# Reordered engine schedules, half-tile waits and more warming matmuls in an eight-layer gated-attention kernel

### Which function is being tuned?

```python
x = x + tanh(g_xattn[0]) * L0_xattn(layernorm(x), ctx, Wq, Wk, Wv, Wo)   # keys/values from ctx and latents, 32 heads of 128, 4 KV heads
x = x + tanh(g_ffn[0])   * L0_ffn(layernorm(x), ...)                     # bf16 input, dynamic quantization, SwiGLU, 256 wide
x = x + tanh(g_xattn[1]) * L1_xattn(layernorm(x), ctx, ctx, pos, mask, ...)  # rotary, mask, 32 heads, 8 KV heads
x = x + tanh(g_ffn[1])   * L1_ffn(layernorm(x), ...)                     # base + routed LoRA, 8 experts of rank 64
x = x + tanh(g_xattn[2]) * L2_xattn(layernorm(x), ctx, ...)              # 16 heads of 96, 4 KV heads
x = x + tanh(g_ffn[2])   * L2_ffn(layernorm(x), ...)                     # base + top-2 LoRA, rank 16
x = x + tanh(g_xattn[3]) * L3_xattn(layernorm(x), ctx, ctx)              # autocorrelation by Fourier transform, top-8 lags
x = x + tanh(g_ffn[3])   * L3_ffn(layernorm(x), ...)                     # SwiGLU, 1376 wide
```

### What was edited?

The lists of steps of every stage are rewritten: each list has the same work, with `hi` and `lo` and some of the other steps in other places. `WARM` steps are added: five in `START` (one of them waits for the identity's load), and others in `FEED0`, `FEED1` and `MIX`; some of the present ones have another length. A new function `by_halves` does the three passes of the first product of a stage (queries of group 0, `LORA1`, `ROUTE2`, `GATE3:0`): it waits for the first half of the weight tile, does the hi by hi passes of its rows, and waits for the second half only ahead of the rows that need it; the pass with the weights' remainder comes before the pass with the latents' remainder.

```diff
--- before.py
+++ after.py
@@ -284,36 +284,38 @@
 
 
 
-START = """LN:a0 TURN:a0 hi GATES hi lo SPREAD:a0 lo TURN:ctx hi SPREAD:ctx hi lo hi"""
-HEAD = ("""lo hi QUERIES:0:0 VALUES:0:0 hi hi lo lo hi VALUES:0:1 lo hi lo KEYS:0:0 hi hi lo lo lo lo KEYS:0:1
-    QTURN:0:0 hi""",
-        """BLANK QUERIES:1:0 lo lo hi hi QROPE:0 lo QROPE:1 QUERIES:1:1 hi QTURN:1:0""",
-        """lo SPREAD:a2 QUERIES:2:0 VALUES:2:0 VALUES:2:1 hi hi hi lo lo lo hi lo KEYS:2:0 KEYS:2:1 hi hi QTURN:2:0 lo""")
-BODY = ("""lo hi q lo w s o t n v hi hi hi hi x lo lo""",
-        """hi lo q w s lo n o r t hi lo v lo hi hi""",
-        """lo q w hi s lo n o t v hi""")
-TAIL = ("""lo QUERIES:0:7 hi ROPE PTURN:0:5 SCORES:0:6 WO:0:4 lo hi hi SCALE:0:6 QTURN:0:7 lo PV:0:5 PTURN:0:6 hi
-    SCORES:0:7 SCALE:0:7 WO:0:5 lo hi lo lo lo hi PV:0:6 lo KEYS:1:0 hi lo PTURN:0:7 hi WO:0:6 lo PV:0:7 hi hi
-    lo lo VALUES:1:0 WO:0:7 hi""",
-        """PTURN:1:5 SCORES:1:6 QTURN:1:7 WO:1:4 lo lo SCALE:1:6 hi PV:1:5 hi SCORES:1:7 PTURN:1:6 lo hi WO:1:5
-    SCALE:1:7 PV:1:6 lo lo PTURN:1:7 hi PV:1:7 lo WO:1:6 hi WO:1:7 lo hi hi""",
-        """lo QUERIES:2:3 hi SCORES:2:2 PTURN:2:1 QTURN:2:3 WO:2:0 lo hi SCALE:2:2 lo hi PV:2:1 PTURN:2:2 hi SCORES:2:3
-    lo lo SCALE:2:3 PV:2:2 WO:2:1 hi lo hi PTURN:2:3 lo WO:2:2 PV:2:3 hi lo WO:2:3 hi hi lo hi""")
+START = """WARM:q1:3:9 LN:a0 WARM:o:2:25 TURN:a0 hi WARM:q1:9:10 lo hi lo TURN:ctx GATES WARM:o:3:28 WARM:q1:10:11 SPREAD:a0
+    SPREAD:ctx hi hi lo hi lo lo"""
+HEAD = ("""hi lo QUERIES:0:0 VALUES:0:0 hi VALUES:0:1 hi lo lo hi lo hi lo KEYS:0:0 KEYS:0:1 hi QTURN:0:0 lo""",
+        """QUERIES:1:0 QUERIES:1:1 hi BLANK hi QROPE:0 lo lo QROPE:1 QTURN:1:0 hi hi""",
+        """lo SPREAD:a2 hi QUERIES:2:0 lo lo VALUES:2:0 VALUES:2:1 lo hi hi hi hi lo KEYS:2:0 lo KEYS:2:1 lo QTURN:2:0 hi""")
+BODY = ("""hi hi hi lo q w s o lo t n hi lo lo v hi x lo""",
+        """lo hi q w s o lo n r hi t lo v lo hi hi""",
+        """hi lo q o lo w hi s t v n""")
+TAIL = ("""hi QUERIES:0:7 hi ROPE lo hi hi SCORES:0:6 PTURN:0:5 lo WO:0:4 SCALE:0:6 QTURN:0:7 PV:0:5 PTURN:0:6 hi lo hi
+    SCORES:0:7 lo lo lo SCALE:0:7 WO:0:5 hi lo PV:0:6 hi lo KEYS:1:0 hi hi PTURN:0:7 WO:0:6 lo lo hi lo hi PV:0:7
+    VALUES:1:0 WO:0:7 lo hi lo""",
+        """PTURN:1:5 SCORES:1:6 WO:1:4 SCALE:1:6 lo QTURN:1:7 lo PV:1:5 PTURN:1:6 SCORES:1:7 WO:1:5 SCALE:1:7 PV:1:6 PTURN:1:7 hi
+    lo PV:1:7 WO:1:6 hi WO:1:7 hi lo""",
+        """QUERIES:2:3 hi SCORES:2:2 QTURN:2:3 lo PTURN:2:1 hi hi SCALE:2:2 WO:2:0 lo PV:2:1 PTURN:2:2 SCORES:2:3 lo hi hi
+    SCALE:2:3 lo PV:2:2 lo WO:2:1 PTURN:2:3 hi lo WO:2:2 lo PV:2:3 hi hi lo WO:2:3 lo lo hi""")
 BESIDE = """- - MASK HOT - -"""
-FEED0 = """lo OUT:0 LN:f0 VALUES:1:1 hi KEYS:1:1 hi hi hi lo WARM:p:11:0 QUANT0 lo QTURN0:0 lo QTURN0:1 KROPE:0 lo
-    GATE0 QUANT0I WARM:p:15:1 hi hi KTURN:0 QTURN0:2 hi hi KROPE:1 lo hi DOWN0 KTURN:1 hi LN:a1 TURN:a1 lo hi"""
-FEED1 = """OUT:1 LN:f1 lo WARM:v:11:3 TURN:f1 lo MEAN1 LORA1 hi lo ROUTE1 SCORE1 COEF1 hi hi lo BASE1 hi HTURN1 BASE1LO
-    lo lo hi UP1 hi ADD1 WARM:v:14:4 hi LN:a2 hi lo TURN:a2 lo lo"""
-FEED2 = """OUT:2 CONTEXT3 BIAS2 LN:f2 TURN:f2 lo ROUTE2 BASE2 lo HTURN2 BASE2LO ADD2 WARM:v:15:5"""
-MIX = """hi hi LN:a3 lo hi hi FORWARD3 hi WARM:v:7:6 hi INVERSE3 lo lo LAGS3 WARM:v:28:7 lo lo lo WTURN3 MIX3 RESULT3
-    WARM:v:5:8"""
-FEED3 = """LN:f3 TURN:f3 GATE3:0 hi lo GATE3:1 hi lo GATE3:2 HTURN3:0 hi hi hi hi lo lo lo lo GATE3:3 HTURN3:1 hi
-    GATE3:4 hi lo lo hi hi HTURN3:2 GATE3:5 lo HTURN3:3 lo DOWN3:0 HTURN3:4 DOWN3:1 HTURN3:5 ADD3 DOWN3:2"""
+FEED0 = """hi OUT:0 VALUES:1:1 hi lo LN:f0 hi hi QUANT0 lo lo KEYS:1:1 WARM:p:11:0 QTURN0:0 KROPE:0 QTURN0:1 lo hi lo GATE0
+    QUANT0I hi WARM:p:15:1 hi KTURN:0 KROPE:1 QTURN0:2 WARM:t:5:21 lo hi DOWN0 WARM:v:5:30 hi KTURN:1 LN:a1 TURN:a1 hi hi"""
+FEED1 = """hi lo WARM:p:1:24 WARM:o:4:29 lo OUT:1 LN:f1 TURN:f1 hi hi lo WARM:v:3:3 hi WARM:v:5:32 MEAN1 LORA1 hi lo ROUTE1 hi hi
+    SCORE1 COEF1 lo BASE1 hi lo HTURN1 BASE1LO UP1 lo hi lo hi WARM:v:15:4 ADD1 hi LN:a2 lo TURN:a2"""
+FEED2 = """hi hi OUT:2 LN:f2 CONTEXT3 TURN:f2 lo ROUTE2 BASE2 lo BASE2LO hi HTURN2 BIAS2 hi ADD2 WARM:v:13:5 hi"""
+MIX = """hi LN:a3 lo FORWARD3 WARM:v:7:6 INVERSE3 hi WARM:v:3:31 lo WARM:v:27:7 LAGS3 WTURN3 WARM:p:5:23 lo lo MIX3 hi lo lo lo
+    WARM:v:3:27 RESULT3 WARM:v:7:8"""
+FEED3 = """LN:f3 TURN:f3 GATE3:0 hi lo GATE3:1 hi HTURN3:0 lo hi lo hi lo GATE3:2 hi HTURN3:1 lo hi GATE3:3 hi hi lo GATE3:4 lo
+    HTURN3:2 lo hi hi GATE3:5 HTURN3:3 DOWN3:0 lo lo HTURN3:4 DOWN3:1 HTURN3:5 DOWN3:2 ADD3"""
 
 
 def step_of(word):
 
     kind, *rest = word.split(":")
+    if kind == "WARM":
+        return (kind, rest[0], int(rest[1]), int(rest[2]))
     return (kind, *(int(r) if r.isdigit() else r if r == "ctx" or len(r) == 1 else (r[0], int(r[1])) for r in rest))
 
 
@@ -572,6 +574,28 @@
                 pe.wait_ge(act_done, at("act", ("HI", i, 1), "hi"))
                 return splitv[i % SPLIT_SLOTS], at("dve", ("LO", i, 1), "lo")
 
+            def halves(name):
+
+                i = tile_at[name]
+                return dict(w_hi=[at("act", ("HI", i, h), "hi") for h in range(2)], w_lo=[at("dve", ("LO", i, h), "lo") for h in range(2)])
+
+            def by_halves(out, rows, columns, w_hi, w_lo, lhs_hi=None, lhs_lo=None):
+
+                n = len(rows)
+                pe.wait_ge(act_done, w_hi[0])
+                for a, b in ((0, 0), (0, 1), (1, 0)):
+                    for k in range(n):
+                        if b and k in (0, n // 2):
+                            pe.wait_ge(dve_done, w_lo[2 * k // n])
+                        if a and k == 0 and lhs_lo is not None:
+                            pe.wait_ge(dve_done, lhs_lo)
+                        if not a and not b and k == n // 2:
+                            pe.wait_ge(act_done, w_hi[1])
+                            if lhs_hi is not None:
+                                pe.wait_ge(act_done, lhs_hi)
+                        mm = pe.matmul(out, rows[k][a], columns[k][b], start=a == b == k == 0, stop=a == 1 and k == n - 1)
+                return mm
+
             def three(out, lhs, rhs, first=True, last=True, lhs_hi=None, lhs_lo=None, rhs_lo=None, part=slice(3)):
 
 
@@ -601,7 +625,9 @@
 
             def warm(step):
 
-                _, name, n, _ = step
+                _, name, n, place = step
+                if place == 9:
+                    pe.wait_ge(loaded["ident"], 16)
                 bank_free(step, name)
                 for i in range(n):
                     pe.matmul(bank[name][:, 0:P], ident[:, :], ident[:, :], start=True, stop=True)
@@ -677,9 +703,14 @@
             def queries(step):
                 _, lay, g = step
                 latents_in = transposed(("a", lay))
-                w, w_lo = tile_hi(("q", lay, g))
                 o, n = "q%d" % (g % 2), G * HD[lay]
                 bank_free(step, o)
+                if g == 0:
+                    w = splitv[tile_at["q", lay, g] % SPLIT_SLOTS]
+                    by_halves(bank[o][:, 0:n], latents(), [[w[:, a, k * n:(k + 1) * n] for a in range(2)] for k in range(KC)],
+                              **halves(("q", lay, g)), **latents_in).then_inc(pe_done, one(step, "made"))
+                    return
+                w, w_lo = tile_hi(("q", lay, g))
                 three(bank[o][:, 0:n], latents(), [[w[:, a, k * n:(k + 1) * n] for a in range(2)] for k in range(KC)], **latents_in, rhs_lo=w_lo
                       ).then_inc(pe_done, one(step, "made"))
 
@@ -786,10 +817,15 @@
                 quantized(bank["o"][:, :], 2, w, w_lo, I0 // P, 0, D).then_inc(pe_done, one(step, "made"))
 
             def from_latents(step, name, o, n, last=True, part=slice(3)):
-                w, w_lo = tile_hi(name)
                 latents_in = transposed(("f", 1 if "1" in step[0] else 2))
                 if part.start is None:
                     bank_free(step, o)
+                if step[0] in ("LORA1", "ROUTE2"):
+                    w = splitv[tile_at[name] % SPLIT_SLOTS]
+                    by_halves(bank[o][:, 0:n], latents(), [[w[:, a, k * n:(k + 1) * n] for a in range(2)] for k in range(KC)],
+                              **halves(name), **latents_in).then_inc(pe_done, one(step, "made"))
+                    return
+                w, w_lo = tile_hi(name)
                 three(bank[o][:, 0:n], latents(), [[w[:, a, k * n:(k + 1) * n] for a in range(2)] for k in range(KC)], last=last, part=part,
                       **latents_in, rhs_lo=w_lo).then_inc(pe_done, one(step, "made"))
 
@@ -911,9 +947,14 @@
             def gate3(step):
                 m = step[1]
                 latents_in = transposed(("f", 3))
-                w, w_lo = tile_hi(("gate3", m))
                 o, n = GATE_BANKS[m % 3], 2 * gate_columns(m)
                 bank_free(step, o)
+                if m == 0:
+                    w = splitv[tile_at["gate3", m] % SPLIT_SLOTS]
```

(4 more changed lines are left out.)

### What did one profiled run look like?

How to read it: one execution, slowest core, us unless ns; L and a number is a source line. 1 busy time by engine, 2 the same in 40 slices (tenths; PEclk the granted TensorE clock), 3 DMA queues, 4 the chain that set the end, 5 groups by cost and what they waited for, 6 DMA issues and landing times.

```text
span 334.3 us, 4678 instructions; the slowest of 8 cores (331.1 to 334.3 us)
## 1 busy us (share of the span) xinstructions
PE 299.1 (89%) x1614; PEld 247.3 (74%) x1614; DVE 257.9 (77%) x448; ACT 201.8 (60%) x408; POOL 43.2 (13%) x38
## 2 busy tenths in 40 slices
PE   1499999999999788989999988989899989987995
PEld 0378888878888676877888877779887657945883
DVE  3568668988798979899998768684786587984893
ACT  1678577689964364656977971545787446301670
POOL 0000111111301132234443100000013010000000
PEclk9999999999999985999999999999999999999999
DMA  6999999998379714739986552654655623200000
GB/s 174 321 322 322 349 334 350 337 312 286 142 259 300 286 76 158 252 143 324 334 298 248 191 175 97 202 185 155 234 179 199 253 93 125 97 0 0 3 0 31
DMA packets 11111, 68.10 MB, mean 204 GB/s; under 512 B 1360, under 2 KB 1744, under 8 KB 4048
## 3 DMA queue, kind: packets, MB, share of 16 engines
q1 hardware_dynamic: 11088, 67.81, 59.7%
HBM read 67.54 MB, written 0.26 MB: 203 GB/s over the span
## 4 chain that ended last, share of the span: by engine, by line
PE 57%; DVE 21%; ACT 11%; issue 5%; DMA 3%; POOL 2%; SPq 0%; ACTq 0%; DVEq 0%; POOLq 0%
PE bank_q L590 18%; PE bank_o L590 16%; DVE split L1146 6%; PE bank_s L590 5%; ACT prob L1024 4%; PE bank_v L739 3%; DMA gates_sb<-in_gates 3%; PE bank_s L718 3%; ACT split L955 3%; DVE bias L1268 2%; PE bank_p L727 2%; ACT OT L955 1%; POOL qn L1491 1%; DVE x_sb L1140 1%; POOL prob L1507 1%
## 5 line engine op out<-in xcount | busy, mean ns | idle before, releaser
L1146 DVE TENSOR_TENSOR split<-raw,split 128x1024 fp32r<-128x1024 f32 (+3 forms) x130 | 149.3, 1182 | 18.7 <-ACT split L955 18.3
L955 ACT ACTIVATE split<-raw 128x1024 fp32r<-128x1024 f32 (+3 forms) x130 | 123.6, 1001 | 14.5 <-PE bank_o L590 7.8
L590 PE MATMUL bank_q<-split,zT 128*128 128x512 f32 (+2 forms) x312 | 80.3, 408 | 6.0 <-ACT split L955 2.1
L590 PEld LDWEIGHTS bank_q<-split,zT 128*128 128x128 f32 x312 | 59.1, 197 | 19.9 <-ACT zT L955 3.1
L590 PE MATMUL bank_o<-split,OT 128*128 128x512 f32 (+1 forms) x240 | 60.9, 403 | 0.8 <-ACT OT L955 0.8
L590 PEld LDWEIGHTS bank_o<-split,OT 128*128 128x128 f32 (+1 forms) x240 | 44.0, 189 | 10.7 <-issue 1.2
L1507 POOL TENSOR_TENSOR prob<-prob,sinv 128x512 f32<-128x512 f32 (+1 forms) x20 | 18.3, 914 | 173.8 <-DVE sinv L1277 173.8
L1024 ACT ACTIVATE prob<-bank_s,bias 128x128 f32<-128x128 f32 (+1 forms) x80 | 26.6, 346 | 21.1 <-DVE bias L1268 20.9
L1491 POOL TENSOR_TENSOR qn<-rotary 128x512 f32<-128x512 f32 x9 | 19.2, 2137 | 27.7 <-DVE rotary L1231 25.4
L739 PE MATMUL bank_v<-PT,V 128*128 128x256 f32 (+1 forms) x80 | 20.7, 381 | 1.4 <-DVE OT L1284 1.4
L718 PE MATMUL bank_s<-KT,QT 128*128 128x128 f32 (+2 forms) x160 | 20.7, 272 | 0.0
(11 more groups left out here) (195 smaller groups left out, 352.7 us busy)
## 6 DMA issues: line engine op xcount, KB each, us to landing
raw<-in_weights SPq DMA_DIRECT2D x54, 1024.0 KB, 7.8
raw<-in_weights SPq DMA_DIRECT2D x7, 768.0 KB, 4.7
inv<-in_ffn SPq DMA_DIRECT2D x1, 1152.0 KB, 23.5
four<-in_fourier SPq DMA_DIRECT2D x1, 896.0 KB, 9.5
rope_sb<-in_rope SPq DMA_DIRECT2D x1, 512.0 KB, 20.4
raw<-in_weights SPq DMA_DIRECT2D x1, 512.0 KB, 4.3
raw<-in_weights SPq DMA_DIRECT2D x1, 384.0 KB, 4.1
route_sb<-in_route SPq DMA_DIRECT2D x1, 324.0 KB, 7.9
```

What stands on the lines that cost most here:

```text
L590: mm = pe.matmul(out, lhs[i][a], rhs[i][b], start=first and i == a == b == 0, stop=last and i == len(lhs) - 1 and (a, b) == passes[2][:2])
L955: act.activation(dst, src, ACT.Copy, **scaled).then_inc(act_done, one(step, event))
L1146: dve.tensor_tensor(w[:, 1, half(i, h)], raw[i % RAW_SLOTS][:, half(i, h)], f(w[:, 0, half(i, h)]), ALU.subtract).then_inc(dve_done, one(s ...
```

### What were the times without the change?

| | before |
| --- | --- |
| time, median of 3 runs | 336.53 us (336.41 to 336.57) |
| span of the profiled execution, slowest core | 334.3 us |
| spans of the 8 cores | 331.1 to 334.3 us |
| PE (TensorE) busy | 299.1 us (89%) |
| DVE (VectorE) busy | 257.9 us (77%) |
| ACT (ScalarE) busy | 201.8 us (60%) |
| POOL (GpSimd) busy | 43.2 us (13%) |
| 16 DMA queues' engines | 68.10 MB, 204 GB/s over the span |
| chain that ended last | PE 57%, DVE 21%, ACT 11%, issue 5%, DMA 3% |
| mean granted TensorE clock | 0.984 on core 6, the slowest; 0.989 to 0.994 on the others |

### What was expected?

TensorE was taken to bound the kernel (busy 89% of the span, 57% of the chain); 2.5 + 2.7 + 1.0 = 6.2 us, less some tenths, off 336.5 us gave 330.5 us, range 326.5 to 335.0.

### What happened to the run time?

The kernel now needs 0.99% more time.

The changed kernel takes 339.47 us (median of 4, 339.03 to 340.29) against 336.47 us of the kernel before (336.13 to 336.57): the ratio is 1.0099, 95% interval 1.0085 to 1.0113. It is slower by 3.0 us.

What follows compares the result with a forecast made beforehand.

Steps and rivals of the forecast that it cites:

- the start: First query projection: rounding first, half-tile start and warming remove slow matmul and part of the tile wait; counted 2.5 us.
- the clock around the second normalization: Query matmuls and transposes there: two added warming groups, if they hold the clock, return about 2.7 us; somewhat likelier than not.
- the order of the remainders: Products by halves: taking the weights' remainder before the latents' covers most of the 1.2 us wait for zT; 1 us.
- moving weight splits within the attention stages: Attention bodies: splits are only moved and TensorE's work is unchanged, so nothing was counted.
- some tenths: Added warming where it doesn't fit a gap: a cost of some tenths of a us.
- The way to the other side: Four stages: VectorE splits ahead of normalization and softmax, 1.2 us each, delay serial chains; 339 us; chance of slower 0.10.

### Why was the prediction wrong?

The prediction was 330.5 us; the kernel takes 339.47 us against 336.47 us. The three gains that it counted (the start 2.5 us, the clock around the second normalization 2.7 us, the order of the remainders 1.0 us) came to 0.8, about 0.5 and 1.1 us; the second attention stage got 1.6 us shorter, but mostly by its order. The step that failed is that moving weight splits within the attention stages is worth nothing either way because TensorE's work in them is unchanged. The moved splits hold up GpSimd, TensorE waits for it and its clock falls, which costs 3.0 us in the third attention stage; the new order of the first costs about 1.0 us more. What the prediction didn't have at all is a granted clock of 0.81, which costs the changed kernel more than the kernel before.

**The main cause: the order of the third attention stage.** On the slowest cores of the two kernels, run on one chip, this stage takes 52.9 us instead of 49.1 us (+3.8), and everything else together is 1.0 us shorter; the sum is the measured 2.8 us there. With only this stage's list put back, and as many half-tiles split on entry as its old list expects, the stage takes 48.7 us and the span 329.2 to 330.1 us on the six cores at full clock. The kernel before has 330.5 to 334.9 us on that chip. So the rest of the change is a gain at full clock, and this stage's order takes it away. That kernel's time isn't known in an execution with all cores at full clock: two or more cores were held at 0.81 in each of its six, which took 344.3 us and more.

**How it costs that.** GpSimd multiplies the probabilities by their inverse sums; TensorE then transposes them. In the kernel before, what VectorE did in this stage as such a product began read PSUM, or nothing ran there. In the changed kernel the inverse sums of three of the four groups are directly followed by a weight split, which reads two tiles of SBUF. GpSimd in that stage, core 4 before and then core 4 after:

```profile
238.58 1.04 POOL L1507 TENSOR_TENSOR prob<-prob,sinv 128x512 f32<-128x512 f32 x1 [49.74 <-DVE sinv L1277]
243.78 1.04 POOL L1507 TENSOR_TENSOR prob<-prob,sinv 128x512 f32<-128x512 f32 x1 [4.17 <-DVE sinv L1277]
248.67 1.04 POOL L1507 TENSOR_TENSOR prob<-prob,sinv 128x512 f32<-128x512 f32 x1 [3.84 <-DVE sinv L1277]
254.03 1.04 POOL L1507 TENSOR_TENSOR prob<-prob,sinv 128x512 f32<-128x512 f32 x1 [4.33 <-DVE sinv L1277]
```

```profile
239.49 1.93 POOL L1548 TENSOR_TENSOR prob<-prob,sinv 128x512 f32<-128x512 f32 x1 [49.25 <-DVE sinv L1318]
247.51 1.04 POOL L1548 TENSOR_TENSOR prob<-prob,sinv 128x512 f32<-128x512 f32 x1 [6.09 <-DVE sinv L1318]
251.63 1.93 POOL L1548 TENSOR_TENSOR prob<-prob,sinv 128x512 f32<-128x512 f32 x1 [3.07 <-DVE sinv L1318]
257.73 1.93 POOL L1548 TENSOR_TENSOR prob<-prob,sinv 128x512 f32<-128x512 f32 x1 [4.16 <-DVE sinv L1318]
```

Three of four products take 1.93 us instead of 1.04 us. VectorE beside the first of them, and then what TensorE does next and the clock in that place (PEclk is the third number from the end):

```profile
239.24 0.18 DVE L1318 RECIPROCAL sinv<-ssum 128x4 f32<-128x4 f32 x1 [0.98 <-ACT prob L1065]
239.33 3.17 DVE L1187 TENSOR_TENSOR split<-raw,split 128x1024 fp32r<-128x1024 f32 x2
```

```profile
241.48 0.66 PE L758 MATMUL bank_p<-ident_sb,prob 128*128 128x128 f32 x4 [1.99 <-POOL prob L1548]
241.97 1.47 PE L749 MATMUL bank_s<-KT,QT 96*128 96x128 f32 x8
```

```profile
240.00:242.00 2.00, 0.52 (x5) 0.53 (x6) 2.00 (x2) 0.53 (x2) 1.42 (x1) 1.00 0.31 53
242.00:245.00 3.00, 3.00 (x17) 2.67 (x16) 1.86 (x3) 2.34 (x7) 0.00 (x0) 0.57 0.84 311
```

TensorE is idle for 1.99 us, and about 1 us after it the granted clock goes to 1.2 GHz for 3.4 us. That stretch came on six of the eight cores; on core 5 it did not, after the same wait of 1.99 us. So the cost has three layers: the waits at full clock (50.5 us on core 5, which had neither 0.81 nor 0.5 in the stage: +1.4, where TensorE's waits for GpSimd grew from 1.1 to 2.6 us), the stretch at 0.5 (52.1 us on core 4: another 1.6), and stretches at 0.81 on top (52.9 us with 12 us of them: another 0.8). When the scaling was moved on VectorE so that the first product came to 3.66 us, TensorE waited 3.7 us for it, the clock was at 0.5 for 7 us and the stage took 55.0 us on cores at otherwise full clock: a longer wait, a longer slow stretch and a longer stage.

That the split is what makes the product long holds in every profile taken. Of the 1056 products of 128x512 in them, the 424 with no split beside them and the 304 beside which a split began after them took 1.04 us; the 304 whose split had begun before them took 1.93 us (five of them 2.04 to 2.10 us). The other 24 took 2.52 us (16) or 3.66 us (8): there one split, or two, came without a pause behind a copy from PSUM. One such product opens the stage of 55.0 us. That what they share is a port is read from these durations; no run took the port away.

The Trainium skill ("SBUF — State Buffer", section "SBUF: two separate sides") says that VectorE and GpSimd share one port pair under an exclusive lock, which a VectorE instruction with two SBUF inputs takes against a GpSimd instruction that reads SBUF. The 1.04 and 1.93 us of this case agree. It also says that whichever starts first keeps it. The 304 products of 1.93 us and more behind a split and the 304 of 1.04 us ahead of one agree; the 24 of 2.52 and 3.66 us, recorded some 0.4 us ahead of the split that beat them, do not, by this profile's starts.

**The start: 2.5 us were counted, 0.8 us came, and the stage lost them again.** The first query projection did go from 1.2 to 2.4 GHz. But it isn't what the next step waits for: the values wait for ScalarE's rounding of their tile, which ends at 16.64 us on core 5, 0.14 us before they start. Without the added warming the projection starts 1.9 us earlier and runs at 1.2 GHz, and the values start at 16.84 instead of 16.78 us. So the gain, 17.72 to 16.78 us on core 5 and 17.8 to 17.0 us in the median of the cores, is from the order. The row used for the sum was of core 6, whose projection waited 2.1 us for its tile; on core 5 it waited 0.35 us. From the start of the values to the end of the first attention stage the new order then takes 85.5 us instead of 84.4 to 84.8 us at full clock, which gives the gain back; it has one more GpSimd product of 1.93 us. With the new start, the half-tile waits and the old lists elsewhere the kernel was faster, 336.40 us, ratio 0.9955, but 1.1 of the 1.3 us came from the half-tile waits in the last two feed-forward stages.

**The clock around the second normalization: 2.7 us were counted, about 0.5 us came.** The stretch of 3 to 7 us at 1.2 GHz is gone on all cores of the changed kernel, and the second attention stage takes 74.3 us instead of 75.5 to 76.7 us (median 75.9). Most of that is not the clock. On the one core of the kernel before that happened to have no such stretch the stage took 75.5 us, as on the cores with 3.4 us of it. So 1.1 of the 1.6 us belong to the new order and the half-tile waits of that stage, and the clock's share is 0 to 1.4 us by core. In the changed order the same stretch would cost more: with all added warming taken out it is back on seven of eight cores, and the stage takes 75.6 to 76.6 us on them and 74.4 us on the eighth. The feed-forward stage before it, where the warming stands, gained nothing (20.4 against 20.3 us). The 2.7 us was read from core 6, which alone had a second dip.

**The remainders' order: 1.0 us was counted, 1.1 us came.** The last feed-forward stage takes 28.0 instead of 28.9 us, also with its old list, and TensorE's wait of 0.9 us for the remainder of zT is gone from it. The third feed-forward stage gained another 0.2 us with its old list.

**Warming and order in the autocorrelation: the "some tenths" set down for warming that fits no gap came to 0.9 us with the order.** The stage takes 24.9 instead of 24.0 us; without the added warming 24.6 us. So 0.3 us is warming that stands in TensorE's way and 0.6 us the order.

**The way to the other side was named, with 339 us:** splits moved ahead of the normalization's and softmax's steps on VectorE. That they come to stand there was right. That the time fits was luck: the rival counted four or five delays of 1.2 us of VectorE's own over four stages, with the clock falling around the second normalization as before. The runs showed instead that the split holds up GpSimd, in the third stage above all, that TensorE's idle time then costs a slow stretch there, and that a lower clock elsewhere adds to it. Around the second normalization the clock did not fall.

**The stretches at 0.81: not brought by the early warming, but part of the loss.** Each core has stretches with a granted clock of 0.81, in which twelve 512-column matmuls take 3.15 instead of 2.81 us. They were missing in the first profile of the kernel before. Run on one chip, the kernel before has 16 to 30 us of them per core too and takes 336.98 us, and the changed kernel 339.78 us (ratio 1.0090, 1.0058 to 1.0121). With the early warming gone they stayed. But the changed kernel pays more for them. Its first feed-forward stage takes 21.6 us with 15 us of them and 20.4 us with none; in the kernel before 10 to 12 us of them add 0.3 us at most there. In the first attention stage, from the values on, 30 us of them add 3.4 us on its slowest core, and 25 us add 1.8 us on that of the kernel before. With the 0.8 us in the third attention stage that is 5.4 against 1.8 us.

So the 2.8 us between the two slowest cores are, by estimate from these stages: +3.0 us for the third attention stage at otherwise full clock, +3.6 us more at 0.81, and -3.8 us for the rest of the change, gains and losses together, and a core that began earlier. On the median core, by the spans, the changed kernel is 1.3 us slower (335.2 against 333.9 us). Without 0.81 it might be even with the kernel before: the variant with the 55.0 us stage took 338.08 us in an execution without 0.81, and with 50.5 to 52.1 us for that stage this would be 333.6 to 335.2 us, by estimate, against 335.95 us for the kernel before on that chip. The changed kernel itself was never seen so. Whether the larger amount of 0.81 (19 to 60 us per core) belongs to the change is open, and so is why the third attention stage has it in the changed kernel on all cores of that run and in the kernel before on none. It isn't that stage's order alone, for with the old lists behind the new start six cores had it there too, at 49.1 to 50.1 us for the stage.

The Trainium skill ("TensorE: Matmul & The Clock Gate", section "Seeing it yourself") describes 13/16 of the clock for a whole die once three of its cores run dense matmuls, as a limit on current. The level, 0.8125, agrees. That it takes a whole die, and under load, does not: here it came in stretches of 3 to 16 us with full clock between them under the same load, in one profile two cores of a die were held at it for 118 us while the other two were at full clock, and all eight cores of the kernel with the third order back ran their first 223 us without it.

### What carries over to other kernels?

When a list of steps is reordered, look at what stands on VectorE right behind the step that releases a GpSimd instruction: a VectorE instruction with two SBUF operands there made a 1.04 us product 1.93 us. One that reads PSUM did not by itself, but with one or two splits right behind it the product took 2.52 or 3.66 us. On a chain that is mostly TensorE, price an added wait with what follows it: here 2 us idle brought 3.4 us at half clock on six of eight cores, so 1.5 us more of waiting cost the stage 3.0 us on those and 1.4 us on the others. Price a lower clock anew too: 15 us at 0.81 cost a feed-forward stage 1.2 us, where 10 to 12 us of it had cost 0.3 us at most. And speeding up a step gives nothing where the next one waits for another engine: read what ended the wait of the step behind it, on more than the slowest core.

### What did the runs show that was not expected?

- A product on GpSimd can lose to a VectorE split that starts 0.42 us after it: 3.66 us, when two splits came right behind a copy from PSUM. When a split came 0.69 us after the product's start, after a pause of VectorE, the product kept its 1.04 us and the split took 1.43 instead of 1.22 us.
- The granted clock has a third level in these traces, 0.8125, on pairs of neighbouring cores (0 and 1, 4 and 5, ...) at once. It costs 12% on a 512-column product (3.15 against 2.81 us), and not the 23% that the ratio of the clocks would give.
- A stage's list put back without the number of split half-tiles that it expects on entry cost more than either order: 54.1 to 55.8 us with three remainders missing, 48.7 us with them, because the splits then met other products on GpSimd.
